# Causal attention of 16 heads: score groups of three tiles, and per-block sums gathered on VectorE and transposed for four heads at once

**Profile.** How to read it: one execution, slowest core, us unless ns; L and a number is a source line. 1 busy time by engine, 2 the same in 40 slices (tenths; PEclk the granted TensorE clock), 3 DMA queues, 4 the chain that set the end, 5 groups by cost and what they waited for, 6 DMA issues and landing times. The chain is left out here.

```text
span 2652.9 us, 38356 instructions
## 1 busy us (share of the span) xinstructions
PE 2370.1 (89%) x15087; PEld 1347.2 (51%) x15087; DVE 1214.8 (46%) x2496; ACT 1557.2 (59%) x2199; POOL 627.0 (24%) x543
## 2 busy tenths in 40 slices
PE   8699999999999999998788659999499889839998
PEld 4333333333333333333777548888245555528997
DVE  5312222222222222223656636655477777565564
ACT  4389999999999999996432125544222222115554
POOL 0000000000000000000133445766244443433443
PEclk9889999999999999998899779999799989959999
DMA  5463333334333334302100125565300000032442
GB/s 197 151 79 48 49 49 48 49 48 49 48 49 49 48 49 48 49 1 93 69 25 24 56 65 144 133 154 117 80 17 17 17 25 24 33 115 70 111 123 37
DMA packets 107284, 176.18 MB, mean 66 GB/s; under 512 B 18776, under 2 KB 80728, under 8 KB 104024
## 3 DMA queue, kind: packets, MB, share of 16 engines
q1 hardware_dynamic: 87064, 145.61, 25.9%
q0 software_dynamic: 19968, 27.96, 6.0%
q10 hardware_dynamic: 64, 0.07, 0.0%
HBM read 123.96 MB, written 49.18 MB: 65 GB/s over the span
## 5 line engine op out<-in xcount | busy, mean ns | idle before, releaser
L592 ACT ACTIVATE att_ring<-att_scores 128x1024 f32<-128x1024 f32 x896 | 864.3, 1037 | 80.5 <-PE att_scores L655 58.9
L655 PE MATMUL att_scores<-att_qs,att_ks 49*128 49x512 f32 (+3 forms) x2304 | 482.0, 450 | 24.9 <-DMA att_ks<-att_one_row 16.5
L655 PEld LDWEIGHTS att_scores<-att_qs,att_ks 49*128 49x128 f32 x2304 | 209.3, 185 | 563.8 <-ACT att_ring L592 431.9
L680 PE MATMUL att_psO<-att_ring,att_vs 128*32 128x512 f32 x3584 | 478.7, 606 | 2.2
L604 DVE TENSOR_TENSOR att_diag<-att_diag,const_tri 128x256 f32<-128x256 f32 x256 | 104.7, 420 | 599.5 <-ACT att_diag L592 599.5
L735 POOL COPY att_vs<-values_vall 128x544 f32<-128x544 f32 x16 | 10.7, 668 | 971.5 <-PE att_psO L680 971.1
L592 ACT ACTIVATE att_diag<-att_scores 128x1024 f32<-128x1024 f32 (+1 forms) x256 | 171.0, 728 | 22.9 <-PE att_psO L680 16.1
L680 PE MATMUL att_psO<-att_diag,att_vs 128*32 128x384 f32 (+3 forms) x1024 | 144.4, 446 | 0.0
L2072 POOL TENSOR_TENSOR lin_spread<-lin_qsT,const_head 128x1024 f32<-128x1024 f32 x64 | 120.2, 1900 | 71.7 <-issue 36.5
L680 PEld LDWEIGHTS att_psO<-att_ring,att_vs 128*32 128x32 f32 x3584 | 71.2, 108 | 127.3 <-issue 95.4
L2384 PE MATMUL lin_psA<-lin_spread,lin_kexp 128*128 128x512 f32 x256 | 131.4, 640 | 4.4 <-POOL lin_spread L2072 1.2
(11 more groups left out here) (362 smaller groups left out, 3578.9 us busy)
## 6 DMA issues: line engine op xcount, KB each, us to landing
att_qs<-qparts_dram SPq DMA_DIRECT2D x90, 256.0 KB, 9.6
att_ks<-kparts_dram SPq DMA_DIRECT2D x90, 256.0 KB, 20.0
experts_w<-L_ffn_w SPq DMA_DIRECT2D x16, 1024.0 KB, 7.2
qparts_dram<-qkv_part SPq DMA_DIRECT2D x16, 512.0 KB, 4.3
kparts_dram<-qkv_part SPq DMA_DIRECT2D x16, 512.0 KB, 5.0
first_o<-L_ffn_Wg SPq DMA_DIRECT2D x16, 512.0 KB, 3.8
first_o<-L_ffn_Wu SPq DMA_DIRECT2D x16, 512.0 KB, 4.8
first_o<-L_ffn_Wd SPq DMA_DIRECT2D x16, 512.0 KB, 6.6
```

The source lines that it names most:

```text
L592: nc.scalar.activation(dst, flat(scores[step % BUFS])[:, 0:dst.shape[1]], ACT.Exp).then_inc(p_ok, 1)
L655: ins = t.matmul(flat(scores[(NB * h + u) % BUFS])[:, at:at + GW - q0], ks[h % NSTK][half:half + SROWS + 1, kt * P:(kt + 1) * P], qs[h % N ...
L680: ins = t.matmul(psO[n % 2][32 * c:32 * c + 32, GW - p.shape[1]:], vs[h % 2][:, GT * kg + c, :], p, start=m in STARTS and (qb > 0 or c == ...
```

**Starting point.**

| what | value |
|---|---|
| median of three runs | 2651.55 us (2651.52 to 2654.35) |
| the profiled execution | 2654.72 us, span 2652.9 us |
| TensorE busy, whole span | 2370.1 us (89%) |
| ScalarE busy | 1557.2 us (59%) |
| VectorE busy | 1214.8 us (46%) |
| exponentials into the ring (L592) | 896, mean 1037 ns |
| products with the values, ring and diagonal (L680) | 3584 and 1024 records |
| copies of a block's sums (L609) | 128, mean 692 ns |

**Reference program.**

```python
q = q / math.sqrt(D)                                  # (1, 16, 4096, 16)
scores = jnp.einsum('bhqd,bhkd->bhqk', q, k)
scores = jnp.where(causal[None, None], scores, -jnp.inf)
attn = jax.nn.softmax(scores, axis=-1)
out = jnp.einsum('bhqk,bhkd->bhqd', attn, v)
```

**Modification.** Score groups have three key tiles, in two PSUM buffers of three banks each; the diagonal's four tiles are one step of 1280 columns. At a block's end VectorE adds the four column groups into 32 partitions of an SBUF tile, those of the head's place among four heads. Only after every fourth head TensorE transposes the gathered tile, and VectorE divides for four heads together. Products no longer keep a distance of two steps, and the matmuls that cleared the first block's bank with zeros are gone.

```diff
-ST = 2
-BUFS = 3
+ST = 3
+BUFS = 2
+TOGETHER = P // 32
...
-DIAG_TILES = ((0, 1, 3), (2,))
+DIAG_TILES = (0, 1, 3, 2)
...
-                steps += [(qb, 0), (qb, 1)]
-                products.append((len(steps) + 1, qb, qb))
+                steps.append((qb,))
+                products.append((len(steps), qb, qb))
...
+def turned_with(h):
+
+    return h % TOGETHER == TOGETHER - 1
...
-            if m % NP in ENDS:
-                turns[block_of(m)] = u + 1
+            if m % NP in ENDS and turned_with(m // NP):
+                turns[block_of(m)] = u + 2
...
-        if product_due() and (u - at > 1 or ready[0][0] < u - 3):
+        if product_due():
             product()
-            at = u
...
-            def copy(m):
-                n = block_of(m)
+            def gather(m):
+
+                b = block_of(m)
+                h, n = divmod(b, QB)
                 dve.wait_ge(p_free, NP + m + 1)
-                v.tensor_copy(osb[n % 2][:, :], psO[n % 2][:, :]).then_inc(o_ok, 1)
...
+                    v.tensor_copy(to, bank[0:32, :]).then_inc(added, 1)
+                    for c in range(1, GT):
+                        dve.wait_ge(added, ADDS * b + c)
+                        v.tensor_tensor(to, to, bank[32 * c:32 * c + 32, :], ALU.add).then_inc(o_ok if c == GT - 1 else added, 1)
...
-                v.reduce_sum(sums[:, :, :], parts, AX).then_inc(o_free, 1)
...
+                v.reciprocal(recips[:, :, :], sums[:, :, :, D]).then_inc(recip_ok, 1)
...
-                if m in STARTS:
-                    pe.wait_ge(o_free, QB * h + n + 1)
+                old = QB * h + n - 2
+                if m in STARTS and old >= 0:
+                    if turned_with(old // QB):
+                        pe.wait_ge(o_free, QB * (old // QB // TOGETHER) + old % QB + 1)
+                    else:
+                        pe.wait_ge(o_ok, old + 1)
...
-                if qb == 0:
-                    for c in range(1, GT):
-                        t.matmul(psO[n % 2][32 * c:32 * c + 32, :], none[:, :], operands[0], start=True, stop=False, tile_position=(0, 32 * c))
```

More of the change, by code:

```diff
@@ L412, in bounded_plan @@
             if kt == GT - 1:
-                steps += [(qb, 0), (qb, 1)]
-                products.append((len(steps) + 1, qb, qb))
-    steps += [(0, 0), (0, 1)]
-    products.append((len(steps) + 1, 0, 0))
-    return steps, sorted(products, key=lambda m: m[0]), len(full)
+                steps.append((qb,))
+                products.append((len(steps), qb, qb))
+    steps.append((0,))
+    products.append((len(steps), 0, 0))
+    return steps, sorted(products, key=lambda m: m[0]), -(-len(full) // ST) * ST
 STEPS, PRODUCTS, TILES = bounded_plan()
@@ L442, in bounded_schedule @@
     ready = [(NB * (m // NP) + PRODUCTS[m % NP][0], m) for m in range(NP * H)]
-    beside, turns, at = {u: [] for u in range(1, last + 1)}, {}, 0
+    beside, turns = {u: [] for u in range(1, last + 1)}, {}
     for u in range(1, last + 1):
@@ L471, in bounded_schedule @@
         while u == last and (ready or turns):
-            product() if ready else turn(turn_due())
+            product() if ready and block_of(ready[0][1]) != (turn_due() or 0) + 2 else turn(turn_due())
     return beside
@@ L486, in last_use @@
     order = list(PLACE)
-    uses = [NP * (f // TILES) + MADE_BY[order[f % TILES][0], order[f % TILES][1] // GT] for f in tiles if f >= 0]
+    uses = [NP * (f // TILES) + MADE_BY[order[f % TILES][0], order[f % TILES][1] // GT]
+            for f in tiles if f >= 0 and f % TILES < len(order)]
     return max(uses, default=None)
@@ L511, in attend @@
         pr = [ring[:, 2 * GW * r:2 * GW * (r + 1)].rearrange("p (a q) -> p a q", a=2) for r in range(PR)]
-        none = pool.sb("none", [P, 32])
         longest = pool.sb("longest", [P, 1])
@@ L519, in attend @@
         osb = [pool.sb(f"osb{u}", [P, GW]) for u in range(2)]
+        heads_t = pool.sb("heads_t", [P, QB, GW])
+        recips = pool.sb("recips", [P, GT, TOGETHER])
         mcol = pool.sb("mcol", [P, NT, QB])
@@ L525, in attend @@
         scores = [pool.ps(f"scores{r}", [P, ST, GW]) for r in range(BUFS)]
-        psS = [b[:, :, :] for b in scores[0:2]]
-        psM = [scores[2][:, r, :] for r in range(2)]
+        psS = [b[:, 0:2, :] for b in scores]
+        psM = [b[:, 2, :] for b in scores]
         psO = [pool.ps(f"psO{r}", [P, GW]) for r in range(2)]
@@ L538, in attend @@
             pool.sem(n) for n in ("row_ok", "rows_in", "ones_in", "early_in", "keys_in"))
-        diag_seen, probs_seen, turned, summed, o_free = (
-            pool.sem(n) for n in ("diag_seen", "probs_seen", "turned", "summed", "o_free"))
+        diag_seen, probs_seen, turned, added, o_free = (
+            pool.sem(n) for n in ("diag_seen", "probs_seen", "turned", "added", "o_free"))
         ROWS = len(HALVES) * len(Q_PARTS) * 16
@@ L548, in attend @@
         N_HEAD = sum(e[0] in "MTF" for e in PLAN)
-        CLEARED = 4
+        CLEARED = 3
+        ADDS = GT - 1
         ONES = len(HALVES) * NSTK * 16
@@ L573, in region @@
             if is_diag(u):
-                qb, part = STEPS[u]
-                return diag[(QB - 1 - qb) % 2][:, 2 * GW * part:min(2 * GW * (part + 1), DIAG_W)]
+                return diag[(QB - 1 - STEPS[u][0]) % 2][:, :]
             tiles, first = STEPS[u]
@@ L600, in mask @@
                 dve.wait_ge(p_ok, NB * h + u + 1)
[L601 to L604, removed]
-            def copy(m):
-                n = block_of(m)
-                dve.wait_ge(p_free, NP + m + 1)
-                v.tensor_copy(osb[n % 2][:, :], psO[n % 2][:, :]).then_inc(o_ok, 1)
@@ L611, in divide @@
-            def divide(h, n):
-                qb = QB - 1 - n
-                dve.wait_ge(turned, QB * h + n + 1)
-                parts = psO[n % 2][:, :].rearrange("p (t g d) -> p t d g", t=GT, d=32)[:, :, 0:D + 1, :]
-                v.reduce_sum(sums[:, :, :], parts, AX).then_inc(o_free, 1)
[L617 to L622, removed]
@@ L624, in bounded_vector @@
-            dve.sem_inc(o_free, 2)
+                blocks = diag[(QB - 1 - STEPS[u][0]) % 2][:, :].rearrange("p (a q) -> p a q", q=P)
+                for two in (blocks[:, 0:5:GW // P, :], blocks[:, 7:9, :]):
+                    v.tensor_tensor(two, two, tri.unsqueeze(1).to_broadcast([P, 2, P]), ALU.mult).then_inc(masked, 1)
+            def gather(m):
+                b = block_of(m)
+                h, n = divmod(b, QB)
+                dve.wait_ge(p_free, NP + m + 1)
+                bank = psO[b % 2]
+                to = heads_t[32 * (h % TOGETHER):32 * (h % TOGETHER) + 32, n, :]
+                if n == QB - 1:
+                    v.tensor_copy(to, bank[0:32, :]).then_inc(added, 1)
+                    for c in range(1, GT):
+                        dve.wait_ge(added, ADDS * b + c)
+                        part = to[:, c * P:]
+                        v.tensor_tensor(part, part, bank[32 * c:32 * c + 32, c * P:], ALU.add).then_inc(o_ok if c == GT - 1 else added, 1)
+                else:
+                    v.tensor_copy(to, bank[0:32, :]).then_inc(added, 1)
+                    for c in range(1, GT):
+                        dve.wait_ge(added, ADDS * b + c)
+                        v.tensor_tensor(to, to, bank[32 * c:32 * c + 32, :], ALU.add).then_inc(o_ok if c == GT - 1 else added, 1)
@@ new lines, in divide @@
+            def divide(b):
+                h, n = divmod(b, QB)
+                at = QB * (h // TOGETHER) + n
+                qb = QB - 1 - n
+                dve.wait_ge(turned, at + 1)
+                sums = psO[b % 2][:, :].rearrange("p (t g d) -> p t g d", t=GT, d=32)
+                v.reciprocal(recips[:, :, :], sums[:, :, :, D]).then_inc(recip_ok, 1)
+                dve.wait_ge(recip_ok, at + 1)
+                first = (h + 1 - TOGETHER) * D
+                v.tensor_tensor(o[:, qb * GT:(qb + 1) * GT, first:first + TOGETHER * D].rearrange("p t (g d) -> p t g d", d=D),
+                                sums[:, :, :, 0:D], recips[:, :, :].unsqueeze(3).to_broadcast([P, GT, TOGETHER, D]),
+                                ALU.mult).then_inc(o_free, 1)
+                dve.wait_ge(o_free, at + 1)
@@ L629, in bounded_vector @@
                     if kind == "T":
-                        divide(*divmod(n, QB))
+                        divide(n)
                     elif n % NP in ENDS:
-                        copy(n)
+                        gather(n)
         def bounded_tensor(pe):
@@ L648, in score @@
                 if is_diag(u):
-                    qb, part = STEPS[u]
-                    parts = [(qb, GT * qb + m, DIAG_AT[m] - 2 * GW * part, P * m) for m in DIAG_TILES[part]]
+                    qb = STEPS[u][0]
+                    parts = [(qb, GT * qb + m, DIAG_AT[m], P * m) for m in DIAG_TILES]
                 else:
@@ L675, in values, with turn @@
                     operands = [ring[:, f * GW:(f + 1) * GW] for f in place]
-                if qb == 0:
-                    for c in range(1, GT):
```

(12 more changed lines are left out.)

**Outcome.** New time over old: 1.0547, so slower.

The kernel after takes 2796.51 us median (2793.4 to 2802.47, four runs), the kernel before 2651.53 us beside it: ratio 1.0547, 95% interval 1.0525 to 1.0569. It is 145 us slower, outside the range of 2615 to 2700. The profiled execution took 2793.7 us, 139.0 us more than the profiled one before (2654.72 us).

A forecast was written before the change was run, and what follows sets the result against it. ScalarE was taken to set the pace inside long blocks, TensorE at block ends. About 4 us a head saved stood against 5 us of gather stalls; block by block 69.3 us a head against 68.5, giving 2664 us, range 2615 to 2700.

The forecast's parts named there:

- 14 by its words: Attention, counted block by block: 69.3 us a head against 68.5, so 14 us slower in all.
- the turns were booked only as a saving: TensorE at block ends: three heads in four lose four transposes (0.59 us a block), about 3.5 us a head saved.
- The gather's price: VectorE at block ends: copy and three additions about 2.8 us, next mask behind them; TensorE stalls 5 us a head.
- The saving: TensorE in attention: fewer transposes, no zero matmuls and cheaper diagonal scores could together save about 4 us a head.
- the 1.6 us forecast: ScalarE: 46 exponentials a head instead of 72 save some 1.6 us, but ScalarE is not the limit at block ends.
- The two score buffers alone: Score buffers between TensorE and ScalarE: with two, ScalarE can't run far ahead through a gather stall; no separate size given.

**Why the prediction was wrong.**

The time was forecast at 2664 us and measured at 2796.51 (before 2651.53). The side was right, the size was not: 12 us of loss were forecast (14 by its words), 145 came. Of these some 93 us go with the turns, told next, and some 50 us with all heads alike: each loses 5 us to the gather and saves 2.

**The step that failed: the turns were booked only as a saving.** A turn is the transposition and division of one block, which now fall on every fourth head, for four heads at once; a head that does none is called plain here. The prediction counted that three heads in four lose their transposes, and priced the fourth head by its work alone. It did not read where the schedule puts that work. `if product_due(): product()` comes first, and the transposition stands in the `elif`. The list that `bounded_schedule` makes shows what follows. Before, a head had 72 steps for 36 products, and all transpositions but the last two found a step without one, three steps behind their block's last product. With groups of three and one step for each diagonal a head has 46 steps for the same 36 products. In a head that transposes, four of the eight transpositions (15 of 32 in the whole kernel) find no free step in time and go to the forced place, right ahead of the product that needs the bank; most of the others slide too, up to nine steps. At the forced place VectorE has just begun the next block's gather (copy and additions, 2.85 us), then does the mask (0.76 us), then the division (0.72 us), while TensorE waits in order, up to 3.45 us, four times and 11.1 us in all in the head looked at. This is the main cause: with the transposition merely moved ahead of the product, the kernel took 2728.66 us, 67.9 us less; with transposition and division left out it took 2703.43 us, 93.1 us less. A head that transposes took 89.0 us in the trace where one before took 68.46 us.

A part of that is the clock. Behind TensorE's waits of 1.9 to 3.5 us in such a head the granted clock drops from 1.00 to 0.50, from the level of 2.4 GHz to that of 1.2 GHz; a stretch with both in it, such as 742.5 to 747 us, has 0.62:

```profile
722.00:732.00 10.00, 6.28 (x41) 2.07 (x41) 5.41 (x11) 6.71 (x5) 0.00 (x0) 1.00 0.00 0
...
734.20:736.00 1.80, 1.80 (x10) 0.18 (x8) 0.00 (x0) 1.72 (x2) 0.00 (x0) 0.50 0.00 0
...
742.50:747.00 4.50, 4.50 (x24) 1.27 (x24) 0.73 (x2) 2.25 (x2) 0.00 (x0) 0.62 0.00 0
```

A diagonal product that held TensorE 0.97 us at full clock (713.59 to the next scores at 714.56) held it 1.85 us (734.18 to 736.03). Against the plain head before it, the head that transposes has 9.2 us more idle time on TensorE (15.25 against 6.07) and 8.2 us more busy time (73.78 against 65.55). Of the 8.2 some 3.5 are an estimate for the transposes themselves (24 more records, six groups of 0.59 us); the rest is longer matmuls. The granted clock is 1.00 in the plain heads at 592.10 and 827.55 us, where TensorE's longest wait is 1.2 us, 0.93 in the head with the long waits and 0.95 in the one behind it. The Trainium skill, TensorE: Matmul & The Clock Gate, section What's actually happening, says that "the default state is throttled, and activity releases the throttle"; the trace agrees in that the clock falls behind the long waits and is back at 1.00 after more work.

**The gather's price was right.** Forecast were 2.8 us for copy and additions, the diagonal product 3.7 us after the block's last one, and 5 us of stall a head. The trace shows 0.68 + 2.13 us with 0.04 between, and 3.7 us from the gather's start to the diagonal product (643.01 to 646.70). With the additions left out a head took 66.5 us where it took about 71.5 with them, both without turns: 5.0 us. Most of it is order: with the mask worked ahead of the gather, the same work, the head took 68.3 us and the kernel 47.0 us less. Of the 1.8 us a head that are left, 1.2 us are one wait at the head's end, where the additions hold the bank that the next head's first product wants. The Trainium skill, VectorE: DVE Perf Modes, section on the TRN2 errata, has 691 ns for an fp32 addition of 512 columns; the trace has 685 ns.

**The saving was over-sized.** About 4 us a head were forecast for TensorE, though the terms named add up to 6.5 us (3.5 for transposes, 0.6 for the zero matmuls, 0.3 in each of eight blocks). With additions, transposes and divisions all left out, a head took 66.5 us against 68.46 before: 2 us, although the forecast still kept a quarter of the transposes. One reason can be read in the traces, and no run isolates it: the score matmuls, of which the forecast has only a saving. Counted from each matmul's start to the next one's, a head's score matmuls hold TensorE 26.6 us before (the head from 621.22 us) and 29.2 us after (the plain head from 592.10 us). So 4.7 us of transposes are gone from a plain head, and TensorE's busy time falls by 2.5 us only (68.01 to 65.55). At 2.6 us in each of 16 heads the groups of three would cost some 42 us, an estimate; it lies hidden in the kernel without additions, transposes and divisions, which took 30 us less than the one before. Before, four score tiles in two steps took 0.66 us (642.64 to the product at 643.30); after, a group of three takes the same (673.93 to 674.59):

```profile
642.64 0.73 PE L655 MATMUL att_scores<-att_qs,att_ks 49*128 49x512 f32 x4
...
643.30 1.07 PE L680 MATMUL att_psO<-att_ring,att_vs 128*32 128x512 f32 x8
```

```profile
673.93 0.73 PE L676 MATMUL att_scores<-att_qs,att_ks 49*128 49x512 f32 x3
674.59 0.16 PEld L702 LDWEIGHTS att_psO<-att_ring,att_vs 128*32 128x32 f32 x8 [0.36 <-issue]
```

The program puts even tiles on the array's first 64 rows and odd ones on the other 64, so an odd group leaves one tile without a partner. ScalarE did save: 61.4 us busy a head against 62.8, near the 1.6 us forecast, but TensorE's matmuls waited only 0.2 us a head for it.

**The two score buffers alone cost little.** The forecast feared that ScalarE can't run far ahead through a stall. ScalarE does stand idle behind each stall, but without stalls the buffers hold up little: with only the copy left of the gather, and no turns, TensorE was busy 65.59 of 66.52 us. Whether a third buffer would shorten the stalls, no run shows.

**What to carry to other kernels.**

Where engines work through one fixed list in program order, read for each new instruction what stands ahead of it on its own engine when its consumer waits: here order alone, the turn behind a gather and the mask behind a gather, was worth 68 and 47 us with the work unchanged. Fewer steps for the same products also means fewer free ones. When a scheduler gives work a place only "if nothing else is due", and the change fills the steps, that work slides to its deadline; look at the deadline's neighbours before pricing it by its duration. And work that is put off to one head in four is not paid by the mean: the head that does it has its own critical path, and its stalls can take the clock down too.

**What the runs showed of the hardware that was not expected.**

Three score tiles, on alternate halves of the array's rows, held TensorE as long as four: 0.66 us. A VectorE copy out of PSUM over 32 partitions took 680 ns, and one over 128 partitions 692 ns before: here a quarter of the partitions cost the full price per instruction, as the forecast had it, and the four instructions of a gather 2.85 us. Waits of 1.9 to 3.5 us, in a stretch that was otherwise dense, were followed by matmuls at a granted clock of 0.50, and the loss ran on into the next head (74.8 us and a clock of 0.95, against 71.5 and 1.00).
